# Last feed-forward stage: another order of TensorE's work, and unread matmuls at three of its waiting points

## The edit

The second product of a pair's first tile moves from behind the second tile's transposes and mm1 to directly behind the first tile's transposes. The transposes of the second tile now stand ahead of mm1 of pair r+1's second tile. In the streams of the other engines the order of the steps in which they have work stays as it was. TensorE also issues matmuls of the identity with a part of w1, whose result nobody reads, into the bank of x's transposes: 10 before it waits for the rounded x, 8 before it waits for the rounded rows of a pair's first tile, 8 before it waits for that tile's evicted transposes.

```diff
-        order = [("q2_transpose", -1, 0), ("h", 1, 0), ("stats", 0, 0), ("mm1", 1, 1), ("q2_transpose", -1, 1), ("h", 1, 1),
-                 ("mm2", -1, 0), ("shift", 0, 0), ("add", -1, 0), ("mm2", -1, 1), ("gelu", 1, 0), ("quantize_x", 2, 0),
+        order = [("q2_transpose", -1, 0), ("h", 1, 0), ("stats", 0, 0), ("mm2", -1, 0), ("q2_transpose", -1, 1), ("mm1", 1, 1),
+                 ("h", 1, 1), ("shift", 0, 0), ("add", -1, 0), ("mm2", -1, 1), ("gelu", 1, 0), ("quantize_x", 2, 0),
                  ("xq", 2, 0), ("add", -1, 1), ("x_transpose", 2, 0), ("deq1", 2, 0), ("mm1", 2, 0),
                  ("affine", 0, 0), ("quantize", 0, 0), ("deq2", 0, 0)]
...
         @block.tensor
         def _(pe):
+            def busy(count):
+
+                for _ in range(count):
+                    nc.tensor.matmul(ps[:, XT_BANK, :], identb[:, :], w1[:, 0, 0:512], start=True, stop=True)
+
             def step(what, b, t, par):
                 n = b * 2 + t
                 if what == "x_transpose":
 
                     pe.wait_ge(s["invT_done"], b)
+                    if not (isinstance(b, int) and b < 3):
+                        busy(10)
                     for i in range(2):
                         pe.wait_ge(s["rounded1"], b * 2 + i + 1)
...
                 if what == "q2_transpose":
+                    if t == 0 and not (isinstance(b, int) and b == PAIRS - 1):
+                        busy(8)
                     pe.wait_ge(s["rounded2"], n + 1)
                     pe.wait_ge(s["q2T_done"], n)
                     for k in range(IT):
                         op = nc.tensor.transpose(q2T_psum[:, k, :], halves(y[par][:, t, k * P:k * P + P]), identh[:, :])
                     op.then_inc(s["q2T_full"], 1)
                 if what == "mm2":
+                    if t == 0:
+                        busy(8)
                     pe.wait_ge(s["q2T_done"], n + 1)
                     pe.wait_ge(s["added"], n)
```

## What the kernel has to compute

```python
def bitlinear158(x, w, b):
    xq = act_quant(rms_norm(x))          # rounded to -128..127 per token
    wq = weight_quant(w)                 # rounded to -1..1
    return jnp.einsum('bsd,od->bso', xq, wq) + b
...
h = jax.nn.silu(bitlinear158(x, w1, b1))         # 512 -> 2048
h = jax.nn.gelu(h, approximate=False)
h = layer_norm(h, ln_g, ln_b)
return bitlinear158(h, w2, b2)                   # 2048 -> 512
...
x = x + jnp.tanh(g_ffn[1]) * _L1_ffn_ref(_layernorm(x, axis=-1), ...)
```

## The kernel as it stood

| | us |
|---|---|
| median of 3 runs | 1870.75 |
| lowest, highest | 1867.55, 1875.85 |
| profiled execution | 1870.97 |
| its span | 1869.2 |
| TensorE, VectorE, ScalarE busy in the span | 1509.5, 957.9, 775.5 |

### Its profile

How to read it: one execution, slowest core, us unless ns; L and a number is a source line. 1 busy time by engine, 2 the same in 40 slices (tenths; PEclk the granted TensorE clock), 3 DMA queues, 4 the chain that set the end, 5 groups by cost and what they waited for, 6 DMA issues and landing times. The chain is left out here.

```text
span 1869.2 us, 25778 instructions
## 1 busy us (share of the span) xinstructions
PE 1509.5 (81%) x9599; PEld 885.7 (47%) x9692; DVE 957.9 (51%) x1636; ACT 775.5 (41%) x1013; POOL 270.2 (14%) x274
## 2 busy tenths in 40 slices
PE   3588888888629999994889999999999975666755
PEld 2444444443618888882444554535545432222322
DVE  2555655561354354443645655446554517677664
ACT  1144544444113334330343434434343335766763
POOL 0000002000034222201221111202111002111110
PEclk8799999998759999997899999999999997777877
DMA  6323323330425535514110100001000021000000
GB/s 194 74 66 78 74 64 66 73 62 25 161 87 177 177 137 181 192 52 161 34 36 1 36 13 25 23 14 36 12 25 2 2 74 68 12 12 11 11 23 23
DMA packets 43630, 121.33 MB, mean 65 GB/s; under 512 B 6881, under 2 KB 11793, under 8 KB 39697
## 3 DMA queue, kind: packets, MB, share of 16 engines
q1 hardware_dynamic: 36098, 100.63, 18.0%
q0 software_dynamic: 5760, 18.88, 3.2%
q10 hardware_dynamic: 1680, 0.49, 0.1%
HBM read 80.24 MB, written 23.07 MB: 55 GB/s over the span
## 5 line engine op out<-in xcount | busy, mean ns | idle before, releaser
L510 DVE TENSOR_REDUCE w_neg_max<-ps 128x2 f32<-128x512 f32 x256 | 173.6, 689 | 117.5 <-PE ps L702 78.1
L610 ACT ACTIVATE w_probs<-ps 128x512 f32<-128x512 f32 (+1 forms) x256 | 131.8, 543 | 150.5 <-PE ps L722 114.3
L990 DVE TENSOR_REDUCE c_neg_max<-ps 128x4 f32<-128x1024 f32 x128 | 155.4, 1223 | 58.2 <-PE ps L1124 57.6
L1062 ACT ACTIVATE c_probs<-ps 128x1024 f32<-128x1024 f32 x128 | 124.9, 1033 | 45.6 <-PE ps L1142 45.5
L2078 PE MATMUL ps<-f_w,f_xqT 128*128 128x512 bf16 x247 | 90.1, 528 | 32.6 <-ACT f_h L2019 31.7
L698 PE MATMUL ps<-w_kT,w_qT 99*64 99x256 bf16 x1024 | 106.4, 289 | 8.8 <-DVE w_neg_max L510 4.7
L1124 PE MATMUL ps<-c_kT,c_qT 48*128 48x256 f32 x512 | 66.1, 349 | 51.8 <-DVE c_neg_max L990 37.4
L719 PE MATMUL ps<-w_qT,w_kT 102*128 102x512 bf16 (+1 forms) x256 | 90.9, 358 | 12.6 <-DVE w_neg_max L510 5.0
L1124 PEld LDWEIGHTS ps<-c_kT,c_qT 48*128 48x128 f32 x512 | 43.4, 210 | 107.7 <-DVE c_neg_max L990 47.0
L722 PE MATMUL ps<-w_mask_k,identb 128*128 128x512 bf16 (+1 forms) x239 | 83.5, 352 | 0.0
L698 PEld LDWEIGHTS ps<-w_kT,w_qT 99*64 99x64 bf16 x1024 | 38.5, 109 | 90.9 <-issue 74.8
(11 more groups left out here) (294 smaller groups left out, 3183.6 us busy)
## 6 DMA issues: line engine op xcount, KB each, us to landing
m_wgu<-in_m_wgu SPq DMA_DIRECT2D x8, 1408.0 KB, 6.1
y_d<-m_y SPq DMA_DIRECT2D x8, 1280.0 KB, 6.3
c_qT<-c_q_hi SPq DMA_DIRECT2D x64, 128.0 KB, 4.2
c_w_raw<-in_f_w SPq DMA_DIRECT2D x8, 1024.0 KB, 6.8
m_w_raw<-in_f_w SPq DMA_DIRECT2D x8, 1024.0 KB, 7.4
m_wd<-in_m_wd SPq DMA_DIRECT2D x8, 768.0 KB, 6.7
c_ctxT<-in_ctxT SPq DMA_DIRECT2D x8, 512.0 KB, 3.7
c_qT<-c_q_lo SPq DMA_DIRECT2D x32, 128.0 KB, 4.7
```

The costliest lines, as they stand in the source:

```text
L510: nc.vector.tensor_reduce(neg_max[:, t, h:h + 2], bank(*j).rearrange("p (h k) -> p h k", h=2), AX.X, ALU.max, negate=True).then_inc(done[j ...
L610: nc.scalar.activation(weights(n), src, ACT.Exp).then_inc(done[jobs.slot(j)], 1)
L990: nc.vector.tensor_reduce(neg_max[:, t, :, 2 * ip:2 * ip + 2, gi], banks(*j).rearrange("p r (i k) -> p r i k", i=2), AX.X, ALU.max, negate ...
L1062: nc.scalar.activation(probs[:, n % RING, :, :], banks(*j), ACT.Exp).then_inc(done[jobs.slot(j)], 1)
```

## On the chip

Faster: a run takes 1.4% less time than it did.

| | us |
|---|---|
| before, median of 4 runs | 1872.91 (1867.55 to 1875.85) |
| after, median of 4 runs | 1844.63 (1842.21 to 1846.98) |
| ratio | 0.9856, 95% interval 0.9828 to 0.9883 |
| span of the profiled execution, before and after | 1869.2 and 1840.5 |

A forecast was written before the change was run, and what follows sets the result against it. The prediction took a chain between the engines to bound the 36.4 us round. Six rounds at 4.3 us (26 us), about 1 us in the last, less 2 us, made 25 us: 1846 us, range 1829 to 1864 us.

The forecast's parts named there:

- No engine is full and a chain sets the round: Last stage: TensorE, VectorE and ScalarE busy 24.41, 26.27 and 25.21 of 35 us; a chain between engines bounds 36.4 us.
- The new times of the product, the transposes and mm1: In the 36.4 us round: product ends at about 1685.7, second tile's transposes at 1686.8, mm1 at about 1692.
- VectorE's 4.90 us go: In the 36.4 us round: VectorE's 4.90 us wait for the first tile's second product vanishes.
- ScalarE takes 0.6 of them back: Same round: ScalarE takes back 0.6 of VectorE's 4.9 us.
- Gelu ends 4.3 us earlier: Same round, behind mm1's second silu: Gelu estimated to end some 4.3 us earlier than before.
- Six rounds at 4.3 us, 26 us: The six rounds that have both products gain 4.3 us each, 26 us.
- The last round, 1 us gained: Last round: about 1 us gained, as the product starts sooner but the second transposes later.
- 2 us off for unread matmuls that come out late: TensorE, filled some 30 of 32 us: 2 us taken off for places where unread matmuls come out late.
- The clock that stays low, as the way to a slower kernel: At 450 ns, unread matmuls take 11.7 us a round, transposes slip 4 to 5; 1876 us. Slower by over 0.5%: 0.06.

## Looking back

### Why the prediction was right

The kernel went from 1872.91 to 1844.63 us, ratio 0.9856 (0.9828 to 0.9883); the forecast was 1846 us in a range of 1829 to 1864 us. The direction and the mechanism were right; several terms were off and partly cancelled, so that the forecast came so near is in part luck.

**Main cause.** Two chains of a round end at nearly the same point. VectorE waits for the second product of a pair's first tile. ScalarE waits for the second tile's transposes, evicts them and only then runs the silus of mm1 and Gelu. The new order puts both ahead of mm1, the first product of the next pair's second tile. With both moves and eight unread matmuls ahead of the product the kernel takes 1840.02 us. With the transposes left behind mm1, all else as there, it takes 1858.71 us, and ScalarE waits 6.22 us for them in a round. With the transposes moved and the product left behind mm1 (no unread matmul) it takes 1859.75 us, and VectorE waits 3.82 us for the product. Both moves without any unread matmul give 1852.04 us. The rest is the clock: behind pauses of 2.4 to 3.2 us the moved product takes 5.0 to 5.7 us and not 3.63, and the eight unread matmuls ahead of it give that back, 12.0 us in the whole. That both chains bind is shown by the waits that each move leaves. The times show it less sharply, as each move alone already gave some 16 us: in both of these kernels the rounds of 38.6 us, in which mm1 had run slowly to its end, are gone too.

**No engine is full and a chain sets the round: right.** After the change TensorE, VectorE and ScalarE are busy for 27.65, 27.12 and 25.75 of 32 us; the prediction had put TensorE at some 30.

**The new times of the product, the transposes and mm1: right in every second round.** Counted from the start of ScalarE's rounding (f_y), the prediction put the product's end at 9.5 us, the transposes' end at 10.6 and mm1's at about 15.8. The trace has 9.6, 10.5 and 15.4 us in the rounds of 31.6 us, and 11.2, 12.1 and 16.9 us in a round of 33.1 us, where the first tile's transposes come late (below).

**VectorE's 4.90 us go, and ScalarE takes 0.6 of them back, as Gelu ends 4.3 us earlier: a good number by two slips.** VectorE's wait went whole. These are ScalarE's steps in the round of before that was used:

```profile
1676.16 4.08 ACT L2037 ACTIVATE f_y<-f_y,f_magic,f_q_scale 128x2048 f32<-128x2048 f32 x2 [1.88 <-DVE f_q_scale L1986]
...
1697.66 3.71 ACT L2027 ACTIVATE f_z<-f_h 128x2048 f32<-128x2048 f32 x2
...
1702.37 1.52 ACT L2008 ACTIVATE f_xc<-f_xc,f_magic,f_q_scale 128x512 f32<-128x512 f32 x2 [0.99 <-DVE f_q_scale L1927]
```

Gelu (f_z) started 21.5 us after the rounding (f_y) and starts 17.8 us after it now: 3.7 us earlier and not 4.3. The 4.3 doesn't follow from the prediction's mm1 either, which ended at 1692 in the round above: with half a silu (1.11 us), the table load (1.28) and Gelu (3.71) behind it that gives 1698.1, 3.3 us ahead of 1701.4. But behind Gelu ScalarE had waited 0.99 us for VectorE's scale, which the prediction left out, and that wait went too. So f_xc starts 26.2 us after f_y before and 21.5 us after it now, 4.75 us earlier.

**Six rounds at 4.3 us, 26 us: too small.** They gave 219.9 - 189.7 = 30.2 us, 5.0 a round, and this with the late transposes already in it, for which the prediction took 2 us off apart. The prediction sized all rounds by one of 36.4 us. Every second one was of another kind (38.7, 38.6 and, the last of the six, 33.4 us), with mm1 of the second tile at the low clock to its end and VectorE waiting 7.5 us; one of the rows read before the change showed such a wait of 7.51 us. In both kinds of round the wait went; these three became 7.1, 7.1 and 6.0 us shorter, and the other three, which are now rounds of 33 us, some 3.4 us each.

**The last round, 1 us gained: wrong in sign.** Counted by the start of ScalarE's squares, the round of the last pair but one went from 18.4 to 19.5 us, and the stretch from the last pair's squares to the end from 36.0 to 35.8. In the last round the product did start sooner, at the fast clock: from the last rounding (f_y) to the end of the span it is 20.8 us now and 22.3 before. But ahead of that a pause of 3.72 us stands ahead of the second tile's product, which then takes 6.19 us at a low clock and not 3.61, and VectorE waits 6.48 us for it.

**2 us off for unread matmuls that come out late: the right mechanism, with 4.3 us of waits.** In three of six rounds mm1 of the next pair runs at the low clock, the eight unread matmuls ahead of the first tile's transposes stand behind it, and ScalarE waits 1.28, 1.42 and 1.57 us for these transposes. Without these eight and the ten ahead of x's transposes the kernel takes 1840.02 us and the whole change 1844.63 (the intervals of the ratios overlap), the wait is gone, and the six rounds are 2.7 us shorter in sum.

**The clock that stays low, as the way to a slower kernel: it did not happen.** Over five rounds the granted clock is 0.91 after and 0.78 before. But it is not the mean clock that counts. The unread matmuls in the order of before raised it to 0.89 and moved nothing (1873.73 us, ratio 0.9997, 0.997 to 1.0024), and in its trace mm1 of the second tile still started behind a wait of 3.47 us in five of six rounds, in one of them at 449 ns a matmul to its end.

On the two speeds, the Trainium skill, page "TensorE: Matmul & The Clock Gate", section "Wait — 56ns, not 53.3ns?", gives 426.7 ns from start to start for 512 columns at 1.2 GHz and 215.7 ns at 2.4 GHz. This case's rows agree within 1%. Eight matmuls of mm1 take 3.59 us and 16 of the product 3.63 us. Without the last one's own 0.63 and 0.38 us that is 7 steps of 423 ns and 15 steps of 217 ns; as averages of whole groups it is 449 and 227 ns.

What stays open is the share of the product's own move. At the low clock it isn't resolved: with both moves and no unread matmul the kernel takes 1852.04 us, with the transposes' move alone 1859.75, and the intervals of their ratios (0.9848 to 0.9951, 0.9891 to 0.9953) overlap. With unread matmuls the transposes' move alone was not run. Nor was the old order run with an mm1 that is fast in every round.

### What to carry to other kernels

When a wait on one engine is to be removed, ask what the next engine's own chain reaches at the same point: here the product's move, with eight unread matmuls, gave 16.7 us and left ScalarE waiting, the transposes' move, without any, gave 15.7 us and left VectorE waiting, and both moves with the eight gave 34.6 us. Here unread matmuls paid only in the pause directly ahead of work that sets the round; 8 there gave 12 us, and 18 elsewhere gave nothing. Beside the 8 they even seem to cost some 4 us, a difference that the intervals don't resolve, and in its trace the eight ahead of the first tile's transposes came late behind real work. Size a change by all the rounds of a loop, as neighbouring ones can differ by 2 us.

### What the runs showed of the hardware

- Whether a group behind a pause was slow was not settled by the pause alone. Behind 2.77 us without work the moved product took 5.73 us for its 16 matmuls, but behind 2.76 us eight of mm1 took 1.90 us, all fast. Behind 2.06 us the product took 3.63 us in one round and 5.3 us in another of the same kernel (both moves, without the eight ahead of the product). Behind 3.47 us mm1 was slow from its start each time (2.8 to 3.6 us for its first eight), and behind pauses of about 1.05 us the product was fast throughout (3.63 us).
- In the whole change ten unread matmuls at the fast rate (2.32 us at 1653.24) ahead of x's transposes did not keep mm1 of the next pair fast. Between them stood pauses of 1.19 to 1.28 us and short transposes, and mm1 at 1659.52 ran slowly for 8 of its matmuls (3.62 us) and the next 8 (3.59 us), in every second round. In the other rounds it was fast for at least its second half (7 recorded in 1.67 us).
- The extra work did not slow its neighbours: with 26 unread matmuls a round, VectorE's passes over 2048 columns kept their 2346 ns in the mean (2344 to 2346), and ScalarE's evictions went from 1960 to 1963 ns.
